# Subtractions reordered, the residual added on VectorE, and the last down step as one float32 product, in a transformer block on eight cores

**Trace summary.** One profiled execution on the slowest core, in us unless ns is written; L12 is line 12 of the kernel. 1 busy time (PEld: TensorE's weight loads), 2 busy tenths in 40 slices (PEclk: granted clock), 3 DMA queues, 4 the chain that ended last, 5 costly groups with the idle time before them and its releaser, 6 DMA issues.

```text
span 168.7 us, 3033 instructions; the slowest of 8 cores (165.1 to 168.7 us)
## 1 busy us (share of the span) xinstructions
PE 159.0 (94%) x1267; PEld 125.9 (75%) x1267; DVE 120.5 (71%) x163; ACT 84.4 (50%) x110; POOL 46.1 (27%) x40
## 2 busy tenths in 40 slices
PE   7989599999999999699999999999999999999993
PEld 2357477768668676266665699999989999988883
DVE  0296616989983699997567775987687879789432
ACT  0277646475458996477510598633396322340200
POOL 5051931969997996000001100000000000000000
PEclk9999879999999999999999999988889999999999
DMA  4999999500077002940019910086250000000003
GB/s 58 216 313 330 357 296 264 175 0 0 0 210 293 0 4 42 298 163 4 0 31 315 325 79 4 0 239 262 43 206 0 0 4 0 0 2 4 0 0 124
DMA packets 6077, 19.66 MB, mean 117 GB/s; under 512 B 816, under 2 KB 1072, under 8 KB 5808
## 3 DMA queue, kind: packets, MB, share of 16 engines
q1 hardware_dynamic: 5440, 18.48, 34.7%
q10 hardware_dynamic: 624, 0.99, 2.4%
HBM read 18.95 MB, written 0.52 MB: 115 GB/s over the span
## 4 chain that ended last, share of the span: by engine, by line
PE 69%; DVE 16%; ACT 7%; DMA 4%; POOL 1%; issue 1%; POOLq 0%
PE quad L581 8%; DVE wo_lo L925 6%; DVE neg_max L902 5%; PE quad L585 4%; DMA y<-x_in 4%; PE quad L559 4%; PE quad L564 4%; PE quad L560 4%; PE last L564 3%; PE last L560 3%; PE last L559 3%; PE bank L276 3%; PE last L470 3%; PE bank L278 3%; PE bank L277 2%; PE bank L564 2%
## 5 line engine op out<-in xcount | busy, mean ns | idle before, releaser
L902 DVE TENSOR_REDUCE neg_max<-quad 128x4 f32<-128x2048 f32 x8 | 18.4, 2294 | 2.6 <-PE quad L355 2.5
L651 POOL TENSOR_TENSOR gu_lo<-gu_raw,gu_hi 128x1024 fp32r<-128x1024 f32 x7 | 16.6, 2409 | 0.0
L470 PE MATMUL last<-warm 128*128 128x512 bf16 x55 | 15.7, 437 | 1.0 <-POOL warm L609 1.0
L685 ACT ACTIVATE gu_hi<-gu_raw 128x1024 fp32r<-128x1024 f32 x16 | 16.3, 1054 | 0.0
L627 POOL TENSOR_TENSOR wqk_lo<-wqk_raw,wqk_hi 128x512 fp32r<-128x512 f32 x7 | 10.4, 1499 | 10.5 <-ACT wqk_hi L685 10.5
L743 ACT ACTIVATE probs<-quad 128x1024 f32<-128x1024 f32 x11 | 11.0, 1025 | 3.7 <-DVE p_sum L934 2.0
L559 PE MATMUL quad<-xn2T_hi,gu_hi 128*128 128x256 f32 x48 | 12.5, 292 | 0.3 <-ACT xn2T_hi L685 0.3
L827 ACT ACTIVATE h_abs<-h 128x512 f32<-128x512 f32 x8 | 5.1, 632 | 15.5 <-DVE h L1047 15.5
L623 POOL TENSOR_TENSOR rstd<-var_eps,neg_half 128x1 f32<-128x1 f32 x6 | 3.6, 594 | 33.6 <-DVE var_eps L872 33.6
L560 PE MATMUL quad<-xn2T_hi,gu_lo 128*128 128x256 f32 x48 | 12.4, 290 | 0.0
L560 PE MATMUL last<-xn2T_hi,gu_lo 128*128 128x256 f32 x48 | 12.0, 283 | 0.0
(11 more groups left out here) (187 smaller groups left out, 446.5 us busy)
## 6 DMA issues: line engine op xcount, KB each, us to landing
gu_raw<-w_gu_in SPq DMA_DIRECT2D x16, 512.0 KB, 7.6
dn_raw<-w_down_in SPq DMA_DIRECT2D x8, 512.0 KB, 6.3
wqk_raw<-w_qk_in SPq DMA_DIRECT2D x3, 512.0 KB, 13.2
wv_raw<-w_v_in SPq DMA_DIRECT2D x1, 1024.0 KB, 16.2
wo_raw<-w_o_in SPq DMA_DIRECT2D x1, 1024.0 KB, 23.8
wqk_raw<-w_qk_in SPq DMA_DIRECT2D x2, 256.0 KB, 10.3
lora_o_raw<-lora_o_in SPq DMA_DIRECT2D x1, 384.0 KB, 22.3
y<-x_in ACTq DMA_DIRECT2D x1, 256.0 KB, 7.2
```

The costliest lines, as they stand in the source:

```text
L470: nc.tensor.matmul(bank[:], warm[:], warm[:].unsqueeze(1).to_broadcast([P, 4, P]), start=True, stop=True)
L651: nc.gpsimd.tensor_tensor(piece(WLO, s, p), piece(RAW, s, p), piece(WHI, s, p).bitcast(F32), ALU.subtract).then_inc(lo_done[s, *p], 1)
L685: return nc.scalar.activation(dst, src, ACT.Copy)
L902: nc.vector.tensor_reduce(neg_max[:, g, t, 0:P:HD], quad[:], AX.X, ALU.max, negate=True)\
```

**Starting point.**

- median of 3 runs: 170.95 us (169.28, 170.99, 170.95)
- the profiled execution: 170.51 us; span of its slowest core 168.7 us
- spans of the eight cores: 165.1 to 168.7 us
- mean granted TensorE clock: 0.973 on the slowest core, 1.000 on the fastest
- busy, share of the span: TensorE 94%, VectorE 71%, ScalarE 50%, GpSimd 27%
- the chain that ended last: TensorE 69%, VectorE 16%, ScalarE 7%, DMA 4%, GpSimd 1%

**Computes.**

```python
# x: 4 sequences x 512 tokens x 512; feed-forward width 2048
def lora_linear(x, W, b, Bm, Am):
    return x @ W.T + b + 0.5 * ((x @ Bm.T) @ Am.T)
n = layernorm(x)
q, k, v = (lora_linear(n, ...) for each of q, k, v)      # 16 heads of 32
attn = softmax(q @ k.T * 32 ** -0.5)
x = x + lora_linear(attn @ v, Wo, bo, Bo, Ao)
n = layernorm(x)
h = silu(n @ w_gate) * (n @ w_up)
h = h * (the two largest |h| of each four neighbours)
x = x + h @ w_down
```

**Patch.** It touches many orders at once:

- GpSimd makes b_lo ahead of wqk_lo(0, 1). It no longer makes ident_r, y_lo and the third gate/up rest of step 1, which goes to VectorE. VectorE makes the second half of wo_lo behind the first p_sum.
- The residual is no longer two identity products for each token tile on TensorE (y_hi, y_lo); VectorE adds y to the projection, and takes the statistics and the normalisation from y in SBUF. `project_o(0)` stands behind the last scores and sums.
- The normalisations of tokens move between ScalarE and VectorE: tile 1 of the first and tile 0 of the second on ScalarE (`normalise_act`), the others on VectorE. The loads of x are shared out otherwise between two queues, and the warming products are counted otherwise.
- The last down step (s = 3) takes h and dn_raw as they are, one float32 product in place of three of parts. So its hi and lo parts, of h and of the weights, are no longer made.

```diff
-WARM_UP, WARM_LN, WARM_LN_LATE = 28, 11, 2
-WARM_BETWEEN = (3, 3, 4, 4)
+WARM_UP, WARM_LN, WARM_LN_MID, WARM_LN_LATE = 20, 8, 2, 2
+WARM_BETWEEN = (7, 1, 2, 3)
...
         @block.tensor
...
-            def residual(t):
...
-                for part in (y_hi, y_lo):
-                    nc.tensor.matmul(ps_oproj[t][:], ident_r[:], part[:, t, :], start=part is y_hi, stop=False)
...
                 scores(b)
-                if b == BATCHES_OF_SCORES - 1:
-                    for t in range(QT):
-                        residual(t)
-                    project_o(0)
                 weigh(b - 1)
                 if b in (3, 5, 7):
                     sums(b // 2 - 1)
+            project_o(0)
             weigh(BATCHES_OF_SCORES - 1)
...
-            def down_half(s, half, at):
...
+            LAST_ORDER = (0, 2, 1, 3)
+
+            def down_last():
+
+                s = SB - 1
+                for n, j in enumerate(LAST_ORDER):
+                    pe.wait_ge(loaded[s, "dn", j // 2], 16)
+                    pe.wait_ge(h_kept, 2 * s + 1 + j % 2)
+                    mm = nc.tensor.matmul(ps_y[0][:], h[:, j, 0:P], dn_raw[s][:, j, :], start=False, stop=n == J - 1)
                 mm.then_inc(down_done, 1)
+                for half in range(2):
+                    cols = slice(half * D // 2, (half + 1) * D // 2)
+                    for n, j in enumerate(LAST_ORDER):
+                        mm = nc.tensor.matmul(ps_last[half][:, 0:D // 2], h[:, j, P:2 * P], dn_raw[s][:, j, cols], start=n == 0,
+                                              stop=n == J - 1)
+                    mm.then_inc(down_done, 1)
...
-            for s in range(1, SB):
+            for s in range(1, SB - 1):
                 down(s)
+            down_last()
 
         @block.gpsimd
...
-            nc.gpsimd.tensor_copy(ident_r[:], ident[:]).then_inc(consts_ready, 1)
...
+            pool.wait_ge(b_hi_done, 1)
+            nc.gpsimd.tensor_tensor(b_lo[:], b_raw[:], b_hi[:].bitcast(F32), ALU.subtract).then_inc(b_lo_done, 1)
             pool.wait_ge(wqk_lo_done, 1)
             weight_qk_lo(0, 1)
-            pool.wait_ge(b_hi_done, 1)
-            nc.gpsimd.tensor_tensor(b_lo[:], b_raw[:], b_hi[:].bitcast(F32), ALU.subtract).then_inc(b_lo_done, 1)
...
-            nc.gpsimd.tensor_tensor(y_lo[:], y[:], y_hi[:].bitcast(F32), ALU.subtract).then_inc(residual_step, 1)
...
-            for p in GU_PIECES[0:3]:
+            for p in GU_PIECES[0:2]:
                 lo_part(1, p)
...
         @block.scalar
...
+            def normalise_act(n, dst, src, done):
+
+                act.wait_ge(var_ready, n + 1)
+                nc.scalar.activation(neg_mean[:, n:n + 1], mv[:, n, 0:1], ACT.Copy, scale=-1.0).then_inc(nmr_step, 1)
+                act.wait_ge(rstd_ready, n + 1)
+                act.wait_ge(nmr_step, 2 * done + 1)
+                nc.scalar.activation(nmr[:, n:n + 1], neg_mean[:, n:n + 1], ACT.Copy, scale=rstd[:, n:n + 1]).then_inc(nmr_step, 1)
+                act.wait_ge(nmr_step, 2 * done + 2)
+                nc.scalar.activation(dst, src, ACT.Identity, bias=nmr[:, n:n + 1], scale=rstd[:, n:n + 1]).then_inc(xn_ready, 1)
...
         @block.vector
...
             ln1_stats(0)
+            ln1(0)
             ln1_stats(1)
-            neg_mean_rstd(0)
             ln1_stats(2)
-            neg_mean_rstd(1)
             ln1_stats(3)
...
-            for i in range(2):
-                weight_o_lo(i)
+            weight_o_lo(0)
             for g in range(G - 1):
...
+                else:
+                    weight_o_lo(1)
+                    for p in GU_PIECES[2:]:
+                        lo_part(1, p)
...
+            dve.wait_ge(residual_step, QT)
             for t in range(QT):
                 dve.wait_ge(oproj_ready, t + 1)
-                x_stats(TT + t, ps_oproj[t][:])
-            normalise(TT, xn2[:, 0, :], ps_oproj[0][:])
+                nc.vector.tensor_tensor(y[:, t, :], ps_oproj[t][:], y[:, t, :], ALU.add).then_inc(x2_kept, 1)
+                dve.wait_ge(x2_kept, t + 1)
+                x_stats(TT + t, y[:, t, :])
```

More of the change, by code:

```diff
@@ L34 @@
 RING = 3
-WARM_UP, WARM_LN, WARM_LN_LATE = 28, 11, 2
-WARM_BETWEEN = (3, 3, 4, 4)
-ACT_LN = 2
+WARM_UP, WARM_LN, WARM_LN_MID, WARM_LN_LATE = 20, 8, 2, 2
+WARM_BETWEEN = (7, 1, 2, 3)
 GU_PIECES = [("gu", j) for j in range(J)]
@@ L69, in block_kernel @@
         dn_raw = [sb(f"dn_raw{i}", lo, [J, D]) for i, (_, lo) in enumerate(dn_at)]
-        GU_SLOTS, HT_SLOTS = len(gu_at), 3
+        GU_SLOTS = len(gu_at)
         wqk_hi = sb("wqk_hi", 32, [G, 2, KT, P], F32R)
@@ L90, in block_kernel @@
         a_raw = sb("a_raw", 148, [3, D])
-        y_hi, y_lo = sb("y_hi", 148, [QT, D], F32R), sb("y_lo", 152, [QT, D], F32R)
         xn = sb("xn", 156, [TT, D])
@@ L119, in block_kernel @@
         rstd = sb("rstd", 207.0625, [3 * QT])
-        ident_r = sb("ident_r", 205.5, [P], F32R)
-        nmr = sb("nmr", 207.375, [ACT_LN])
+        neg_mean = sb("neg_mean", 207.375, [3 * QT])
+        nmr = sb("nmr", 207.40625, [3 * QT])
         neg_half = sb("neg_half", 207.125, [1])
@@ L171, in block_kernel @@
         stats_step, var_ready, rstd_ready = sem("stats_step"), sem("var_ready"), sem("rstd_ready")
-        nmr_ready, xn_ready, ln_ready, ln_hi_done, ln_done = sem("nmr_ready"), sem("xn_ready"), sem("ln_ready"), sem("ln_hi_done"), sem("ln_done")
+        nmr_step, xn_ready, ln_ready, ln_hi_done, ln_done = sem("nmr_step"), sem("xn_ready"), sem("ln_ready"), sem("ln_hi_done"), sem("ln_done")
         wqk_hi_done, wqk_lo_done = sem("wqk_hi_done"), sem("wqk_lo_done")
@@ L227, in _ @@
         def _(sp):
-            for t in range(0, TT, 2):
+            for t in range(QT):
                 sp.dma_start(x_raw(t), x[:, t, :]).then_inc(x_loaded[t], 16)
@@ L460, in project_o @@
                     for w_part in (wo_hi, wo_lo):
-                        nc.tensor.matmul(ps_oproj[t][:], oT_hi[:, g, at], w_part[:, g, :], start=False, stop=False)
+                        nc.tensor.matmul(ps_oproj[t][:], oT_hi[:, g, at], w_part[:, g, :],
+                                         start=g == 0 and w_part is wo_hi, stop=False)
                     if t == 0:
@@ L542, in _ @@
                 mm.then_inc(ln_ready, 1)
+                if i == 0:
+                    keep_warm(WARM_LN_MID, banks[4])
             keep_warm(WARM_LN_LATE, banks[4])
@@ L572, in down @@
                     at = slice(t * P, (t + 1) * P)
[L573 to L577, removed]
                     for j in range(J):
@@ L580, in down @@
                         for part in (dn_hi, dn_lo):
-                            nc.tensor.matmul(ps_y[t][:], hT_hi[s % HT_SLOTS][:, j, at], part[s][:, j, :],
+                            nc.tensor.matmul(ps_y[t][:], hT_hi[s][:, j, at], part[s][:, j, :],
                                              start=s == 0 and j == 0 and part is dn_hi, stop=False)
@@ L584, in down @@
                     for j in range(J):
-                        mm = nc.tensor.matmul(ps_y[t][:], hT_lo[s % HT_SLOTS][:, j, at], dn_hi[s][:, j, :], start=False,
-                                              stop=s == SB - 1 - t and j == J - 1)
+                        mm = nc.tensor.matmul(ps_y[t][:], hT_lo[s][:, j, at], dn_hi[s][:, j, :], start=False,
+                                              stop=s == SB - 2 and t == QT - 1 and j == J - 1)
                     mm.then_inc(down_done, 1)
-            def down_half(s, half, at):
[L591 to L596, removed]
-                mm.then_inc(down_done, 1)
+            LAST_ORDER = (0, 2, 1, 3)
[5 more added lines that the diff above has]
+                    mm = nc.tensor.matmul(ps_y[0][:], h[:, j, 0:P], dn_raw[s][:, j, :], start=False, stop=n == J - 1)
+                mm.then_inc(down_done, 1)
+                for half in range(2):
[4 more added lines that the diff above has]
+                    mm.then_inc(down_done, 1)
             for s in range(SB):
@@ L671, in _ @@
                 nc.gpsimd.tensor_tensor(y[:, t, :], y[:, t, :], bo_sb[:], ALU.add).then_inc(residual_step, 1)
-            pool.wait_ge(residual_step, QT + 1)
-            nc.gpsimd.tensor_tensor(y_lo[:], y[:], y_hi[:].bitcast(F32), ALU.subtract).then_inc(residual_step, 1)
             for p in GU_PIECES[2:]:
                 lo_part(0, p)
-            for p in GU_PIECES[0:3]:
+            for p in GU_PIECES[0:2]:
                 lo_part(1, p)
@@ L748, in oT_hi_part @@
                 hi_of(oT_hi[:, g, :], o_norm[:, g % 2, :], bias[:, 2, g:g + 1]).then_inc(oT_hi_done, 1)
-            for t in range(1, TT, 2):
+            for t in range(QT, TT):
                 act.dma_start(x_raw(t), x[:, t, :]).then_inc(x_loaded[t], 16)
@@ L754, in _ @@
             act.dma_start(bias[:], bias_cols).then_inc(bias_loaded, 16)
-            for t in range(ACT_LN):
-                ln1_act(t)
+            ln1_hi(0)
+            act.wait_ge(xn_ready, 1)
+            normalise_act(1, xn[:, 1, :], x_raw(1), 0)
             weight_qk_hi(0, 0)
```

(55 more changed lines are left out.)

**Forecast.** TensorE, busy 94% of the span, was taken as the bound. Terms of 1.5 + 1.7 + 1.5 - 0.5 - 1.9 = 2.3 us less gave 168.6 us; with possible clock savings, 168.2 us was likeliest, range 165.8 to 170.4.

**Effect.** Change in run time: -2.8%.

| | before | after |
|---|---|---|
| median | 170.91 us (6 executions, 169.28 to 171.24) | 165.72 us (6 executions, 165.15 to 166.14) |
| ratio, after to before | | 0.9717, 95% interval 0.9672 to 0.9762 |
| the profiled execution | 170.51 us, span 168.7 us | 165.84 us, span 164.0 us |
| spans of the eight cores | 165.1 to 168.7 us | 160.5 to 164.0 us |
| mean granted clock, slowest core | 0.973 | 0.990 |

The change made the kernel faster by 2.8% by the ratio (4.8 us), by 5.2 us between the medians.

The account below looks back on a forecast made before the run.

Parts of the forecast that it names:

- the residual: Residual products off TensorE and group 2's reciprocals sooner: 1.5 us less; VectorE's addition ahead of the second normalisation: 0.5 us more.
- the last down step: Last down step as one float32 product: 7.1 to 8.0 us in place of 5.4 us, 1.9 us more.
- The wait for b_lo: TensorE's early 2.1 us wait for GpSimd's b_lo: 1.5 us counted as saved, since the last xnT_lo comes later.
- The clock: Granted clock of 0.81 at 18.8 to 28 us, behind b_lo's wait: a shorter wait might save up to 1.5 us more.
- The wait for p_sum: TensorE's 1.7 us wait for p_sum, behind wo_lo subtractions stretched by GpSimd's own: all 1.7 us go.
- The way to a slower kernel: Float32 slower on the whole array, thinner early warm-up halving the clock: 1.5 us each, 171.6 us; over 1% slower, chance 0.07.

**Why the prediction was nearly right, and what it sized wrongly.**

The forecast was 168.2 us with a range of 165.8 to 170.4 us; the median measured is 165.72 us, 0.1 us below the lower edge, and the ratio of 0.9717 times 170.9 us gives 166.1 us, just inside. The direction was right. The waits and instructions add up to what was forecast of them, 2.3 us, in part because two misses (the residual by 0.4 us, the last down step by 0.6 us) nearly cancel. The gain of 4.8 to 5.2 us was about twice the 2.7 us forecast, mainly because the clock was counted too low.

- **The main cause.** Early in the kernel TensorE stood idle for 2.1 us, for b_lo, the rest of a low-rank factor that GpSimd made behind a weight part it could as well have made later. Moving b_lo alone in the kernel before took it from 171.3 to 167.9 us between the medians, by the ratio 2.1 us less (0.9878, 0.9771 to 0.9985); putting it back alone in the kernel after cost 1.5 us (168.1 against 166.6 us). That wait, and the clock that TensorE lost behind it, were the largest cost that went: 1.4 us and, by the estimate below, 1.5 to 2.3 us. The other large piece is TensorE's wait of 1.7 us for the first softmax sums, which went to nothing.
- **The wait for b_lo: 1.5 us forecast.** Right. From the first statistics to the first product of u the shortest cores went from 11.6 to 10.2 us, and the term was reasoned as it turned out: VectorE's longer list of normalisations kept back part of the 1.8 us that b_lo alone gave (in the kernel after TensorE waits 0.6 to 0.7 us for VectorE's xnT_lo on five of eight cores, and not at all where b_lo alone was moved).
- **The clock: 0.4 us counted, up to 1.5 us named.** This is the step that failed. It was read as a possible saving on one core. But in before a core lost some clock in two cases of three (138 of 208 cores, in 26 executions, under a mean of 0.995), and the time is that of the slowest of eight, so nearly every execution paid for one that lost it twice: the slowest core was at 0.98 or less in 20 of 26. Cores at 0.98 have a median span of 169.4 us, those at full clock 165.2 us. In the kernel after 66 of 80 cores held full clock, and the slowest was never at 0.98. How much of the gain that is can be estimated: between cores at full clock the median span fell from 165.2 to 161.9 and 162.3 us, 2.9 to 3.3 us, which leaves about 1.5 to 2.3 us of the 4.8 to 5.2 us to the clock, in place of 0.4 us.
- **Why the clock was lost.** That idleness is the cause in the kernel before was shown by leaving the wait as it was and filling it with nine warming products: the products behind it ran at full clock on all eight cores, and 70 of 80 cores held it over the execution (70 of 208 without). The median fell by 1.3 us, but the ratio says 0.7 us, and its interval (0.9903 to 1.0013) just reaches no change. In the kernel after it is not b_lo's place alone that keeps the clock: with b_lo put back, TensorE waited 1.5 us or more again and the clock behind it stayed at 1.00 on all eight cores. What keeps it there is open; the new counts of warming products were not tested alone. The Trainium skill has the same two levels, in "TensorE: Matmul & The Clock Gate", section "What's actually happening": the gate follows how busy the array was lately. The traces agree: with the loads of x moved alone, the clock was 0.50 from 12 to 14 us, behind an idle stretch of 2.33 us.
- **The wait for p_sum: 1.7 us forecast.** Right in size, 1.6 us (about 20.3 to 18.7 us from the last row maxima to the first sums, on every core). On core 0, VectorE's two wo_lo subtractions had taken 9.33 us against GpSimd's own; now one takes 2.27 us while GpSimd still works, the other 1.22 us after it has ended. The Trainium skill explains it in "SBUF — State Buffer", section "Who interferes with whom": a VectorE instruction with two SBUF inputs and a GpSimd instruction that reads SBUF want the same port, and one blocks wholly; the trace agrees with 9.33 us where 2.4 us would do. Which part of the relief counts was only argued: in the trace of after a second wo_lo of 1.22 us would have fitted ahead of the `probs` that VectorE then waits 1.35 us for, so GpSimd's shorter list looks decisive and wo_lo's place not. The other cores of the kernel before point the same way: on two of them the two wo_lo took about 4 us, and the first sums came no sooner, because VectorE's two additions for p_sum then took 6.74 us in place of 2.36 us. The delay fell on whatever VectorE did while GpSimd ran its five subtractions, and not on wo_lo as such, as the forecast had it from one core. No run took the two changes apart.
- **The residual: 1.5 us gained, 0.5 us lost.** Both near, read from the traces alone. The way from the first sums to the end of the first output projection became 1.2 us shorter, and from there to the first gate product 0.6 us longer (5.4 to 6.0 us), with the addition of 0.70 us on the chain.
- **The last down step, one float32 product in place of three of parts: 1.9 us more forecast.** Right in kind, a little too much: 1.3 us. Put back into parts, with everything else of the change kept, all eight cores took 45.20 us from the first down product to the end and not 46.49 us. Eight float32 records of 512 columns took 3.43 us, 0.43 us each and two to a product, against 0.227 us for a product of parts; the rate read from the narrow strips held on the whole array. The old step was put too low, 5.4 us against 5.8 us in the trace up to VectorE's last addition, and the new one, at 7.1 us, came out at the lower end of what was forecast. The Trainium skill, "FP8 and Floating Point Precision", section "TensorE Precision Notes", has true float32 as four passes; 0.86 us to 0.227 us is 3.8 times.
- **The way to a slower kernel**, a thinner warm-up that costs the clock, was seen, but small: the slowest core of after has a granted clock of 0.89 in its first 15 us, behind a wait of 2.9 us for the first normalised tile. It keeps that core's mean at 0.99, and its first product of u comes 0.6 us later behind its first statistics than on the shortest cores. In a second trace of after three of eight cores, the slowest among them, have 0.79 from 10 to 18 us.
- **When x lands: put at nothing.** Cores at full clock gained 2.9 to 3.3 us where the steps give 2.3 us; with the loads of x put back into the old order their median span was 162.9 us, 2.3 us below before. So 0.6 to 1.0 us on the typical core may be the loads, but on the time, which is the slowest core's, it isn't settled (nothing to 0.8 us between medians), and in the kernel before the same loads, moved alone, made it slower (ratio 1.0106, 1.0037 to 1.0175).
- **Not forecast, and not the change's.** In the trace of before all four cores of one die had a granted clock of 0.81 from 112 to 124 us, and took 70.0 us from the first gate product to the end where the other die took 68.3 us. That 1.7 us is in the difference of the two profiled spans, and is left out of the sum of 2.3 us. The Trainium skill, "TensorE: Matmul & The Clock Gate", section "Seeing it yourself", tells of a limiter that takes a whole die to 13/16, which is 0.81, once three of its cores run dense products, and that holds while the load lasts. The level and the whole die agree; the duration does not, as the stretch was over after 15.1 us with the products going on, and the other die had none. No experiment was made on it.

What stays open: why b_lo's wait cost the clock on so many cores in the old order, and on none of twelve cores traced with b_lo put back in the new one, where the wait was again 1.5 to 2.1 us; and how much hangs on when x lands (nothing to 0.8 us between medians).

**What to carry to other kernels.**

An idle stretch of TensorE early in a kernel should be priced with the clock behind it, and as the slowest of the cores pays it, not the typical one: read the granted clock of all cores in all executions, not of one profile. Where the wait can't be removed, products that keep TensorE busy in it are a cheap test of what it costs. And before adding a subtraction with two SBUF inputs to GpSimd's list, look at what VectorE has to do at the same time; in what order small parts are made (b_lo ahead of wqk_lo) can weigh more than a rewritten product.

**What the runs showed of the hardware that was not expected.**

- A granted clock that falls to 0.50 can do so behind the idle stretch, when the work has resumed: b_lo's wait ended at 18.73 us on core 0 of before, the products of 512 columns then ran 0.23 us apart, and from 19.99 us on about 0.43 us apart, for 3.4 us. With the loads of x moved alone the first two products behind the wait were already 0.54 and 0.42 us apart.
- The same wait of 2.1 us was followed by the lower clock on three of eight cores in one execution and not on the other five.
- A load that lands sooner can delay the kernel: with tile 0 at 5.3 us and tile 1 at 9.0 us VectorE, which takes its list in order, served tile 0 later than when both landed near 7 us: the value that releases tile 0's normalisation came at 10.00 us in place of 9.13 us.
- The same two VectorE subtractions, with the same five of GpSimd beside them, took 9.33 us on one core, about 6.9 us on five and about 4 us on two, and TensorE's first sums, which need the work behind them, still came 20.2 to 20.6 us behind the last row maxima on all eight.
